# Casting a state-space layer's dt weights straight into the matmul ring, and turning its second chunk of x on TensorE

**Trace summary.** How to read it: one execution, slowest core, us unless ns; L and a number is a source line. 1 busy time by engine, 2 the same in 40 slices (tenths; PEclk the granted TensorE clock), 3 DMA queues, 4 the chain that set the end, 5 groups by cost and what they waited for, 6 DMA issues and landing times.

```text
span 2464.2 us, 34230 instructions; the slowest of 8 cores (2438.8 to 2464.2 us)
## 1 busy us (share of the span) xinstructions
PE 1891.2 (77%) x8923; PEld 894.4 (36%) x9078; DVE 1860.8 (76%) x2032; ACT 1534.3 (62%) x2521; POOL 1321.1 (54%) x1118
## 2 busy tenths in 40 slices
PE   6263677766688877578898888888977888786987
PEld 3121333322244433233444444434433444342433
DVE  1384687979998867777988999879789999944430
ACT  3194699878675888687455687874445767511530
POOL 1163676757766544445766666657665666730000
PEclk9676798877699898888999999999978999898999
DMA  9899999997886579777666537365544263567577
GB/s 150 205 251 128 239 255 260 218 252 190 281 272 185 144 237 231 245 219 176 196 209 180 156 107 190 119 163 157 196 131 158 97 180 107 136 199 242 180 198 195
DMA packets 349948, 470.35 MB, mean 191 GB/s; under 512 B 207328, under 2 KB 252768, under 8 KB 349280
## 3 DMA queue, kind: packets, MB, share of 16 engines
q1 hardware_dynamic: 346464, 447.04, 63.0%
q0 software_dynamic: 3296, 21.10, 6.2%
HBM read 389.43 MB, written 91.36 MB: 195 GB/s over the span
## 4 chain that ended last, share of the span: by engine, by line
PE 36%; DVE 18%; ACT 13%; DMA 12%; issue 11%; SPq 5%; DVEq 4%; POOL 0%; ACTq 0%; POOLq 0%
DVE H_t L1323 10%; PE ps L1450 10%; PE ps L1471 7%; PE ps L1412 4%; PE u_ps L1497 4%; ACT a_t L984 4%; PE y_ps L1482 3%; PE ps L1396 3%; PE ps L1460 3%; ACT L1104 2%; DMA xt<-x 2%; DMA sz_s<-szev 2%; SPq L680 2%; DMA xt<-w_d 1%; DMA win_s<-wx 1%
## 5 line engine op out<-in xcount | busy, mean ns | idle before, releaser
L951 POOL TENSOR_TENSOR hc<-H_t,Cb 128x512 bf16<-128x512 f32 x1024 | 1232.3, 1210 | 770.7 <-DVE H_t L1323 765.2
L1323 DVE TENSOR_TENSOR_SCAN H_t<-a_t,h_state,u_ps 128x512 f32<-128x512 f32 x1024 | 1254.4, 1264 | 129.8 <-PE u_ps L1497 66.7
L984 ACT ACTIVATE a_t<-dtb,A_all 128x512 f32<-128x512 bf16 x1024 | 681.3, 713 | 156.0 <-DVE H_t L1323 155.3
L1450 PE MATMUL ps<-wF,xqF 128*128 128x512 fp8e4 x2048 | 504.8, 398 | 91.1 <-ACT gu L1040 60.8
L1497 PE MATMUL u_ps<-diag,wT 128*128 128x256 bf16 x2048 | 340.6, 294 | 259.9 <-DVE H_t L1323 259.1
L1497 PEld LDWEIGHTS u_ps<-diag,wT 128*128 128x128 bf16 x2048 | 200.6, 103 | 462.0 <-issue 366.7
L1482 PE MATMUL y_ps<-hc,ident 128*128 128x512 bf16 x936 | 313.3, 411 | 65.9 <-POOL hc L951 47.7
L1450 PEld LDWEIGHTS ps<-wF,xqF 128*128 128x128 bf16 x2048 | 203.3, 101 | 336.0 <-issue 137.0
L1396 PE MATMUL ps<-xs,wF 128*128 128x512 bf16 x1008 | 250.5, 393 | 4.1 <-ACT szev L1034 2.3
L1471 PE MATMUL ps<-wF,q2F 128*128 128x512 fp8e4 x1024 | 239.5, 386 | 12.7 <-DVE xt L1241 6.5
L1412 PE MATMUL ps<-xnF,wI 128*128 128x512 bf16 x742 | 196.9, 411 | 59.6 <-ACT szev L1034 37.3
(11 more groups left out here) (97 smaller groups left out, 1358.8 us busy)
## 6 DMA issues: line engine op xcount, KB each, us to landing
wF<-wq_s SPq DMA_DIRECT2D x192, 512.0 KB, 4.5
pf<-w_g SPq DMA_DIRECT2D x64, 512.0 KB, 10.4
pf<-w_u SPq DMA_DIRECT2D x64, 512.0 KB, 6.6
wF<-wout_s SPq DMA_DIRECT2D x64, 512.0 KB, 5.2
wF<-wdt_s SPq DMA_DIRECT2D x62, 512.0 KB, 5.2
wI<-win_s SPq DMA_DIRECT2D x112, 256.0 KB, 5.1
xt<-w_d SPq DMA_DIRECT2D x43, 512.0 KB, 5.5
q_s<-gu SPq DMA_DIRECT2D x16, 1024.0 KB, 7.5
```

What stands on the lines that cost most here:

```text
L951: gp.tensor_tensor(blk(hc, t % RC), blk(H_t, t % RH), blk(Cb, t % N), ALU.mult).then_inc(s_hc, 1)
L984: sc.activation(blk(a_t, tau % RA), blk(dtb, k % 3), ACTF.Exp, scale=A_all[:, tau % SL:tau % SL + 1]).then_inc(s_exp, 1)
L1323: ve.tensor_tensor_scan(blk(H_t, tau % RH), blk(a_t, tau % RA), u_tile(tau), h_state[:, at:at + 1], ALU.mult, ALU.add).then_inc(s_scan, 1)
L1450: m = te.matmul(b0[:, :], xqF[:, at:at + 128], blk(wt, k), start=(k == 0), stop=(k == DC - 1))
```

**Timings so far.**

- time, median of 3 runs: 2466.91 us (2463.78 to 2560.76)
- the profiled execution's own time: 2465.86 us
- its span on the slowest core (core 0): 2464.2 us; other cores 2438.8 to 2463.3
- busy: TensorE, VectorE, ScalarE, GpSimd: 77%, 76%, 62%, 54%
- DMA over the span: 470.35 MB, mean 191 GB/s
- DMA packets under 512 B: 207328 of 349948

**Reference program.**

```python
def layer(x):                                  # x: (8, 2048, 1024), f32
    x = x + ssm(layernorm(x))
    return x + ffn(layernorm(x))

def ssm(x):                                    # D_INNER = 2048, STATE_SIZE = 16
    x_ssm, z = split(einsum('bld,ed->ble', x, W_in), 2)
    A = -exp(A_log)
    B, C = x_ssm @ W_B.T, x_ssm @ W_C.T
    dt = softplus(einsum('bld,ed->ble', x_ssm, W_dt) + b_dt)
    # h_t = exp(min(dt_t * A, 20)) * h_(t-1) + dt_t * B_t * x_t ;  y_t = sum_n h_t * C_t
    y = selective_scan(x_ssm, A, B, C, dt) + x_ssm * D
    return (y * silu(z)) @ W_out.T * sigmoid(output_gate)

def ffn(x):                                    # ternary weights, 8-bit activations, inner size 4096
    return bitlinear(silu(bitlinear(x, w_gate)) * bitlinear(x, w_up), w_down)
```

**Change tried.** Three edits of the schedule and the helpers it calls. All 16 dt tiles of the first chunk are cast by GpSimd's queue from DRAM straight into the ring wF (one tile each), TensorE reads them there, and SyncE stores each from the ring to the bf16 copy in DRAM that later chunks load; the 7 casts from DRAM to DRAM and the first chunk's loads from the copy go. The normalised x of chunk 1 is transposed by TensorE in 8 parts at slots 14 to 33 and copied into xnF by ScalarE; its four stores and its transposing DMA go, while those of chunks 2 and 3 stay. The loads of silu(z) are listed at slot 8 of a channel tile, or 5 slots after the eviction of that z if that is later, where they were listed at slot 14.

```diff
--- before.py
+++ after.py
@@ -104,6 +104,9 @@
     out += [(-18 + s, q) for s, q in enumerate(dt_parts(0, 0))]
     out += [(-16, (("bc", 0), 0)), (-15, (("bc", 0), 1)), (-13, (("bt", 0), 0))]
     out += [(-11 + s, q) for s, q in enumerate(dt_parts(0, 1))]
+
+    out += [(6 * (tg - 4) + 14 + h, (("tr", tg, h), 0)) for tg in range(4, 8)
+            for h in range(2)]
     return out + [(8, (("z", 0, 0), 0))]
 
 
@@ -299,9 +302,8 @@
         put("dve", _t2, "stat", "n", _tg)
         put("act", _t2 + 1, "rstd", "n", _tg)
         put("dve", _t2 + (1 if _tg < 4 else 3), "ln1", _tg)
-        if _tg >= 4:
+        if _tg >= 8:
             put("sp", _t2 + 5, "xnstore", _tg)
-put("sp", 36, "xnturn", 1)
 put("sp", 14 * N + 8, "xnturn", 2)
 put("sp", SL + 14 * N + 8, "xnturn", 3)
 
@@ -360,7 +362,7 @@
 
 def nb_value(n):
 
-    return 16 * (n // 2 - 1)
+    return 16 * (n // 2 - 3)
 
 
 NB_TERN = sum(t < PREP[NP0][3] for t, _, _ in NB)
@@ -378,14 +380,15 @@
     put("dve", _k * N + N + 3, "yev", _k)
     put("pool", _k * N + N + 3, "gate", _k)
     put("sp", _k * N + N + 7, "ystore", _k)
-    put("sp", _k * N + N - 2, "zload", _k)
+    put("sp", max(_k * N + 8, EVICT["z", _k // EC, _k % EC][1] + 5), "zload", _k)
+    assert EVICT["z", _k // EC, _k % EC][1] + 5 < _k * N + N + 2
 
 
 
 CASTS = ([(BEGIN + i, "x", i) for i in range(8)]
          + [(BEGIN + 8, "first", 0), (BEGIN + 9, "first", 1),
-            (BEGIN + 10, "dt", 1), (BEGIN + 11, "z", 0)]
-         + sorted([(32 * j - 62, "dt", j) for j in range(2, 8)]
+            (BEGIN + 10, "first", 2), (BEGIN + 10, "first", 3), (BEGIN + 11, "z", 0)]
+         + sorted([(16 * j - 62, "first", j) for j in range(4, EC)]
                   + [(64 * j - 60, "z", j) for j in range(1, 4)]
                   + [(180 + 20 * j, "o", j) for j in range(2)]))
 CAST = {c[1:]: i for i, c in enumerate(CASTS)}
@@ -425,12 +428,13 @@
 for _r, _size, _lead in (("F", RF, 24), ("I", RI, 20)):
     for _i, _w in enumerate(RING[_r]):
         _t = max(NEED[_w] - _lead, BEGIN + 20)
-        if _w[0:2] == ("wdt", 0) and _w[2] < 2:
+        if _w[0:2] == ("wdt", 0):
             assert _i == _w[2]
-            put("sp", -3 + _i, "firststore", _i)
+            assert _i < RF or CAST_AT["first", _i] > DONE[RING["F"][_i - RF]][0] + 2
+            put("sp", -3 + _i if _i < 4 else CAST_AT["first", _i] + 24, "firststore", _i)
             continue
-        if _w[1] == 0 and _w[0] in ("wdt", "wz"):
-            _t = max(_t, CAST_AT[_w[0][1:], _w[2] // (2 if _w[0] == "wdt" else 4)] + 1)
+        if _w[0:2] == ("wz", 0):
+            _t = max(_t, CAST_AT["z", _w[2] // 4] + 1)
         if _w[0:2] == ("wd", 0):
             _t = max(_t, PREP[-1][3] + 3)
         if _i >= _size:
@@ -463,6 +467,11 @@
 def y_value(q):
 
     return q + 1 + min(q + 3, END // 2)
+
+
+def ring_loads(i):
+
+    return sum(j % RF == i % RF for j in range(EC, i + 1))
 
 
 def build_program():
@@ -594,7 +603,7 @@
     s_pabs, s_prnd, s_psgn, s_asum, s_mcol = (
         sem(n) for n in ("pabs", "prnd", "psgn", "asum", "mcol"))
     s_wxst, s_x0, s_wdst, s_first = (
-        sem("wxst"), sems("x0l", 2), sem("wdst"), sems("first", 2))
+        sem("wxst"), sems("x0l", 2), sems("wdst", RF), sems("first", EC))
     s_all = sem("all_out")
 
     def blk(t, i, w=CH):
@@ -685,13 +694,13 @@
             if ring == "F":
                 if i >= RF:
                     sp.wait_ge(s_part, DONE[RING["F"][i - RF]][1])
-                    if i - RF < 2:
-                        sp.wait_ge(s_wdst, 32)
+                    if i - RF < EC:
+                        sp.wait_ge(s_wdst[i % RF], 16 * ((i - RF) // RF + 1))
                 dst = blk(wF, i % RF, 2048)
                 if w[0] == "wdt":
                     ch, c = w[1:]
-                    if ch == 0:
-                        sp.wait_ge(s_cast[CAST["dt", c // 2]], 16)
+                    if ch == 1:
+                        sp.wait_ge(s_wdst[c % RF], 16 * (c // RF + 1))
                     src = wdt_s[c * 128:c * 128 + 128, :]
                 elif w[0] == "wo":
                     p, h, d, s = w[1:]
@@ -725,8 +734,8 @@
 
         def first_store(i):
             sp.wait_ge(s_first[i], 16)
-            sp.dma_start(out=wdt_s[i * 128:i * 128 + 128, :], in_=blk(wF, i, 2048)
-                         ).then_inc(s_wdst, 16)
+            sp.dma_start(out=wdt_s[i * 128:i * 128 + 128, :], in_=blk(wF, i % RF, 2048)
+                         ).then_inc(s_wdst[i % RF], 16)
 
         def z_store(key):
             k, n = key[1] * EC + key[2], ZNUM[key]
@@ -915,7 +924,7 @@
             if i == 0:
                 for s in s_xl + s_x0:
                     gp.wait_ge(s, 16)
-            elif (kind, j) == ("dt", 2):
+            elif (kind, j) == ("first", 4):
                 gp.wait_ge(s_actev, ACT_ORD["wt", 0, 1])
             if i >= 3 and CASTS[i - 3][1] == "first":
                 gp.wait_ge(s_first[CASTS[i - 3][2]], 16)
@@ -929,13 +938,14 @@
                              ).then_inc(s_cast[i], 16)
                 return
             if kind == "first":
-                gp.dma_start(out=blk(wF, j, 2048), in_=w_dt[j * 128:j * 128 + 128, :]
+                if j >= RF:
+                    gp.wait_ge(s_part, DONE[RING["F"][j - RF]][1])
+                    gp.wait_ge(s_wdst[j % RF], 16 * (j // RF))
+                gp.dma_start(out=blk(wF, j % RF, 2048), in_=w_dt[j * 128:j * 128 + 128, :]
                              ).then_inc(s_first[j], 16)
                 return
             if kind == "z":
                 r, dst, src = slice(2048 + j * 512, 2048 + j * 512 + 512), win_s, w_in
-            elif kind == "dt":
-                r, dst, src = slice(j * 256, j * 256 + 256), wdt_s, w_dt
             else:
                 r, dst, src = slice(j * 512, j * 512 + 512), wout_s, w_out
             gp.dma_start(out=dst[r, :], in_=src[r, :]).then_inc(s_cast[i], 16)
@@ -1014,8 +1024,9 @@
                 sc.copy(blk(xs, ch % 2 * EC + c), src[:, :]).then_inc(s_actev, 1)
             elif key[0] == "tr":
                 _, tg, h = key
-                dst = xqF[:, h * 2048:h * 2048 + 2048].rearrange("j (d t) -> j d t", d=4)
-                sc.copy(dst[:, :, tg * 128:tg * 128 + 128],
+                dst = xqF if tg < 4 else xnF
+                dst = dst[:, h * 2048:h * 2048 + 2048].rearrange("j (d t) -> j d t", d=4)
+                sc.copy(dst[:, :, tg % 4 * 128:tg % 4 * 128 + 128],
                         src[:, :].rearrange("j (d t) -> j d t", d=4)).then_inc(s_actev, 1)
             elif key[0] == "wt":
                 k = key[1] * EC + key[2]
@@ -1146,9 +1157,9 @@
             ve.drain().then_inc(s_var, 1)
 
         def nb_free(n):
-            if 2 <= n < 6:
+            if 2 <= n < 10:
                 ve.wait_ge(s_part, part_value(("tr", n - 2, 1)))
-            elif n >= 6:
+            elif n >= 10:
                 ve.wait_ge(s_nbst[n % 2], nb_value(n - 2))
 
         def ln1(tg):
@@ -1374,10 +1385,10 @@
             ring, w = tile_of(key, s)
             i = WIDX[w]
             if ring == "F":
-                if i < 2:
+                if i < EC:
                     te.wait_ge(s_first[i], 16)
                 else:
-                    te.wait_ge(s_wf[i % RF], 16 * (i // RF + (i % RF > 1)))
+                    te.wait_ge(s_wf[i % RF], 16 * ring_loads(i))
                 return blk(wF, i % RF, 2048)
             te.wait_ge(s_wi[i % RI], 16 * (i // RI + 1))
             return blk(wI, i % RI, 1024)
@@ -1403,10 +1414,10 @@
                 else:
                     wt = weights(key, s)
                 if kind == "x" and c == 0:
-                    if ch == 0:
-                        te.wait_ge(s_actev, ACT_ORD["tr", 3, 1])
+                    if ch < 2:
+                        te.wait_ge(s_actev, ACT_ORD["tr", 4 * ch + 3, 1])
                     else:
-                        te.wait_ge(s_xnF, 16 * ch)
+                        te.wait_ge(s_xnF, 16 * (ch - 1))
                 src = xqF if ch == 0 else xnF
                 for k in range(DC):
                     m = te.matmul(b0[:, :], blk(wt, k, 128), blk(src, k),
```

**Effect.** Run time went down by 1.3%.

The changed kernel took 2435.06 us (median of 5 runs, 2430.11 to 2544.12) where the kernel before took 2466.91 us: a ratio of 0.9871, 95% interval 0.9849 to 0.9894, so 1.3% faster and clear of its uncertainty. The slowest core's span went from 2464.2 to 2433.4 us. Some runs of either kernel took 2504.67 to 2587.71 us: in these the cores of a die had a lower granted clock, and the ratios leave them out.

What follows compares the result with a forecast made beforehand. The prediction took transfers to bound the first 400 us, with DMA engines held all the time at about 215 GB/s. From 2467 us it took 38 (transposing DMA) and 20 (dt casts): 2409 us, range 2380 to 2440.

Steps and rivals of the forecast that it cites:

- nothing for the z loads: Earlier loads of silu(z): worth no time, since where they came late the transposing DMA had held them.
- the term for the dt casts: First 400 us: 13 loads of 512 KB go, 31 us of DMA time, of which 20 us return as time.
- the lead that was to be kept: Chunks after the change: untouched, lists in order, so they keep the whole early gain; nothing taken off the sum.
- the term for the transposing DMA: Chunk 1's x, 170 to 310 us: its transposing DMA stalls the scan about 40 us; removing it saves 38 us net.
- The prediction's other reason: SyncE's list, first chunk: a two-tile cast no longer stands before its next load; part of the 20 us for dt casts.
- The rival: GpSimd waits for ring buffers and casts, SyncE for late stores: near 2480 us, at double 2530; slower by over 2%: 0.06.

**Why the prediction was right in direction and range, and where its sum was off.**

The prediction was 2409 us, in a range of 2380 to 2440: 38 us for the transposing DMA, 20 us for the dt casts, nothing for the z loads, and all of it kept to the end. Measured were 2435.06 us. That lies in the range, but only 5 us from its upper end, and in the class (within 2%) that had the smaller chance of 0.32. The direction came from the right mechanism. That the range held owes something to its width, as two steps of the sum failed: the term for the dt casts and the lead that was to be kept.

**The main cause.** The kernel before issued a transposing DMA of SyncE's queue (chunk 1's x, 1 MB) and 2 us later a 1 MB cast of GpSimd's queue, and while both were in flight neither came through (the collision, in what follows): 36 to 60 us for the one, 32 to 57 us for the other on the eight cores, 77 GB/s for everything on core 0. The change takes the transposing DMA away. That the pair was to blame, and not that DMA by itself or its crowded surroundings, is shown from both sides. In the kernel before with only that cast issued 18 slots earlier the transposing DMA stayed and landed in 10 to 13 us, and the time was 2441.77 us (ratio 0.9886), most of the gain of the change's 2435.06 us (0.9871). With the transposes on TensorE alone the cast stayed at its place and landed in 11 to 13 us, and the time was 2444.45 us (0.9910). Both reach scan 96, of 1024, earlier than the kernel before by 26.5 us on the mean of the cores. (Lead, in what follows, is this: the time at which the kernel before reaches a scan, minus the other kernel's, from the busy time of the scan added up in one profiled execution of each.)

**The direction and the term for the transposing DMA: right in mechanism.** The prediction put the 41 us stand of SyncE on the path and took 38 us net. Between scans 48 and 96 the changed kernel gained 45 us on core 0, where the stall was read, and 31 us on the mean of the eight, 17 to 49 us on single ones. So the size was fair, and small for its own core. Core 0 was the slowest before and is within 0.1 us of the slowest now, so its account can be closed: 5 us at the start, 45 for the collision, 14 given back by the last scan and 5 more behind it leave the 31 us by which its span fell. The prediction blamed the transposing DMA by itself, and did not see the cast beside it.

**The term for the dt casts: 20 us forecast, 6 to 9 us found.** The prediction counted 13 loads of 512 KB as bytes saved and said that what is stored stays the same. But a cast from DRAM to DRAM already leaves the copy in DRAM, while a cast into the ring needs a store to make it: 14 loads go and 14 stores come. The DMA total shows it: 470.35 MB in the kernel before and also with the dt casts alone, and the 2.1 MB by which the whole change is lower (468.26) are there with the transposes alone too. What the ring wF gives is a list of SyncE with fewer waits. The prediction's other reason, a cast between SyncE and its next load, was sound: before, SyncE waited 5.0 to 24.2 us on the eight cores for such casts between 72 and 640 us, and now not at all. Most shows at the start: on core 0 the store of the x weights, win_s<-wx, starts at 75.66 us instead of 85.11 on the chain that ends last, where the issue of a load of a cast tile (SPq L713) stood ahead of it. On the eight cores the last of these stores is issued at 70.4 to 75.7 us instead of 77.8 to 90.5. The mean lead by scan 32 is 6.2 us in the changed kernel and 9.3 us with the dt casts alone. That piece of the chain (start us, us, what), in the kernel before and then in the changed kernel:

```profile
77.53 7.43 SPq L713
85.11 30.86 DMA win_s<-wx
...
117.47 10.83 DMA xt<-x
```

```profile
75.66 31.51 DMA win_s<-wx
...
110.29 11.61 DMA xt<-x
```

The load of x that the store holds back, xt<-x, starts at 110.29 us instead of 117.47, and the scans behind it come so much earlier.

With the dt casts alone the kernel took 2442.20 us, ratio 0.9889, but some 19 of its 28 us of lead at scan 96 are again the collision: beside a half-sized cast for which nothing waited the transposing DMA landed in 28 to 36 us. So the parts do not add: each alone brings near 1.0%, both together 1.3%, because they act on the same hole.

**"Later chunks keep the lead": not quite.** Of the mean lead of 37.0 us at scan 96, 28.2 are left at scan 256, the end of the first chunk, and about that to the end. Part of it may be the z loads: listed two slots behind their store for the odd tiles of the first chunk, they held SyncE's list 52.9 us on core 0 instead of 5.6. With the z loads back at slot 14 the mean lead at the last scan was 35.0 us instead of 29.0, but the timed runs show no difference (2437.76 and 2435.06 us, intervals that overlap). That z loads would give nothing was right; whether they cost a few us stays open. Between the same two scans 4.2 us were given back with the dt casts into wF alone and 5.5 with the z loads back, but only 1.5 with the transposes on TensorE alone and 1.9 with one cast moved. This hints that the casts into wF cost there some of what they bring at the start; single executions do not show it, and the cause stays open. The stretch is one with DMA shares of 0.74 to 0.96 in windows of 50 us (250 to 600 us, core 0 of the changed kernel).

**The rival did not happen.** GpSimd's list was to lose time to waits for ring buffers and casts, and SyncE's to waits for stores of tiles cast late. From 72 to 640 us GpSimd's wait for scans is 199.8 us on core 0 against 201.0 before, its other waits there fell from 49.0 us (for silu(z)) to 22.2 us (for a load of C), and its list of waits has none for a cast or a ring buffer, nor has SyncE's one for such a store.

So the sum, redone by what was measured on the mean of the cores: about 6 us at the start, 31 us for the collision, less 8 us given back, is 29 us. The measured difference is 32 us, the forecast one was 58: the dt term was 14 us too large, the term for the transposing DMA 7 us on this mean, and the 8 us given back were not in the sum.

The Trainium skill ("Advanced Engine Details and Errata", section "X-Bar Transpose (TRN2)") says that transposing DMAs are as fast as regular ones. This case agrees where no cast was in flight (1 MB in 6.7 to 12.5 us over all cores and kernels here; on core 0 with the cast moved 11.4 us, beside loads of 512 KB in 6.9 us) and disagrees by a factor of 3 to 5 where one was. The Trainium skill ("DMA: Bandwidth & Descriptors", section "Rules for kernel authors") says that a transpose next to ordinary DMAs needs nothing, in a row about correct data; for time, this case needs the cast kept away.

**What to carry to other kernels.**

When a transfer takes several times what others of its size and kind take in the same trace, look first at what was issued within a few us of it on another queue; here moving one cast was worth nearly as much as rewriting the path of the data. Before counting bytes as saved, write down for each route every transfer from source to last copy, since a load may only turn into a store. With eight cores, read a stall on all of them: here the same collision cost 17 to 49 us. Do not add up the gains of two edits that act on the same hole, and do not count a lead gained early as kept without a look at the stretch behind it.

**What was not expected of the hardware.**

A transposing DMA and a cast by GpSimd's queue slow each other: 52.8 us and 49.3 us together on core 0, with 77 GB/s in the window of 170 to 225 us at a DMA share of 1.16, against 11.4 us and 16.0 us apart, with 277 GB/s in that window. A cast half the size, going to SBUF instead of DRAM, still stretched the transposing DMA to 29.5 us and took 25.3 us itself, with 121 GB/s from 166 to 192 us. A full DMA share therefore does not say that bytes flow: of the windows shown here it stood highest where the least was moved. By what mechanism the two hinder each other the runs do not show.
